# Expert slots as ring jobs between the attention columns, with the gate split over three engines

## The edit

The expert block is taken out of the middle. Its work becomes ring jobs in columns 28 to 81: `turn` (transpose two slots), `up` (one slot's gate and value products into a pair of banks) and `down` (two slots' output products into one bank). For an `up` job VectorE writes half the gate with its bias, x = g/2, then (v + b2) * x; ScalarE takes tanh(x); GpSimd forms the product, tanh times that row plus that row, which is silu(g) * (v + b2). ScalarE reads `down` banks. Slots are stored in fours when their `down` jobs are read; gathers stand in columns 83 to 93, three in each, and their sums three columns later; both batches' output is stored at the end. The product of probabilities and values of a column is one run, after the column's second head, not two halves.

```diff
-MID = GPB * NCOL
-XT0 = 29
+PAIRS = SLOTS // 2
+XS, YS, TH, STORE = 8, 8, 4, 4
+TANH_AFTER = 3
+EXPERT0, EXPERT1 = 28, 82
+GATHER0 = EXPERT1 + 1
-SCATTERS, GATHERS = spread(SCATTER0), spread(MID)
+SCATTERS, GATHERS = spread(SCATTER0, 2), spread(GATHER0, 3)
+def expert_items():
+    out = [("turn", 0)]
+    for p in range(PAIRS):
+        if p + 1 < PAIRS:
+            out.append(("turn", p + 1))
+        out += [("up", 2 * p), ("up", 2 * p + 1)]
+        if p:
+            out.append(("down", p - 1))
+    out.append(("down", PAIRS - 1))
+    return out
+def woven(a, b):
+    out, at = [], 0
+    for i, item in enumerate(b):
+        until = (2 * i + 1) * len(a) // (2 * len(b))
+        out += a[at:until] + [item]
+        at = until
+    return out + a[at:]
...
+        if EXPERT0 <= n < EXPERT1:
+            want = round(len(experts) * sum(width[EXPERT0:n + 1]) / span)
+            here = woven(here, experts[sent:want])
+            sent = want
-        if XT0 <= n < MID:
-            want = SLOTS // 2 * (n + 1 - XT0) // (MID - XT0)
-            here += [("turn", s) for s in range(turned, want)]
...
@@ GpSimd
+            def hidden(s):
+                h, k = hid[:, s % TH], s % 2
+                v, r = v_rows[:, k], ring_at["up", s]
+                pool.wait_ge(ring_done, sum(by_dve[:r + 1]))
+                pool.wait_ge(tanh_done, s + 1)
+                pool.tensor_tensor(h, h, v, ALU.mult).then_inc(turned, 1)
+                pool.wait_ge(turned, s + 1)
+                pool.tensor_tensor(h, h, v, ALU.add).then_inc(hid_done, 1)
...
+                for item in slots[n]:
+                    if item[0] == "up":
+                        hidden(item[1])
@@ ScalarE
-            def gates(s, k):
-                act.wait_ge(up_g, s + 1)
-                act.wait_ge(b1_done, s + 1)
-                for j in range(FJ):
-                    ins = act.activation(silu[:, k, j, :], bank(k, j * SLOT, (j + 1) * SLOT), ACT.Silu,
-                                         bias=b1_e[:, k, j:j + 1], scale=IA1)
-                ins.then_inc(silu_done, 1)
+            def tanh(s):
+                act.wait_ge(halved, FJ * (s + 1))
+                act.activation(hid[:, s % TH], x_half[:, s % 2], ACT.Tanh).then_inc(tanh_done, 1)
...
+                    elif item[0] == "down":
+                        s = 2 * item[1]
+                        if s >= YS:
+                            act.wait_ge(stored, 16 * ((s - YS) // STORE + 1))
+                        ins = act.activation(ys[:, s % YS:s % YS + 2, :].rearrange("p s n -> p (s n)"), bank(b0),
+                                             ACT.Copy)
@@ TensorE
+            def up(s, b0):
...
+                if s % 2 == 0:
+                    expert[s], expert[s + 1] = experts_of(s, 2)
+                e = expert[s]
+                for i in range(2):
                     for j in range(FJ):
-                        dst = bank(2 * i + k, j * SLOT, (j + 1) * SLOT)
+                        dst = bank(b0 + i, j * SLOT, (j + 1) * SLOT)
...
                         pe.matmul(dst, hi, x_hi, start=True, stop=False)
                         pe.matmul(dst, hi, x_lo, start=False, stop=False)
                         mm = pe.matmul(dst, lo, x_hi, start=False, stop=True)
...
-            def prob_values(n, half):
+            def prob_values(n):
...
                 for j in range(G4):
-                    mm = pe.matmul(bank(7, a, z, p0=32 * j, p1=32 * j + HD + 1),
-                                   v_aug[:, tile, G4 * (g % GPB) + j, :], probs[:, n % 3, j, a:z],
+                    mm = pe.matmul(bank(7, at, BANK, p0=32 * j, p1=32 * j + HD + 1),
+                                   v_aug[:, tile, G4 * (g % GPB) + j, :], probs[:, n % 3, j, at:BANK],
                                    start=(kt == 0), stop=(kt == TPC * (c + 1) - 1))
...
-                            if j % 2 == 0 and n >= 2 and n not in (MID, MID + 1):
-                                prob_values(n - 2, j // 2)
+                            if j == 1 and n >= 2:
+                                prob_values(n - 2)
                             run_ring(ring[j])
@@ VectorE
-            def hidden(s, k):
...
-            def output(s, k):
-                dve.wait_ge(down_ready, 2 + s + 1)
-                dve.tensor_copy(ys[:, s, :], bank(4 + k, 0, SH * D)).then_inc(y_done, 1)
...
+            def values_of(s, b0):
+                k = s % 2
+                if s >= 2:
+                    dve.wait_ge(tanh_done, s - 1)
                 for j in range(FJ):
+                    dve.tensor_scalar(x_half[:, k, j], bank(b0, j * SLOT, (j + 1) * SLOT),
+                                      IA1, b1_t[:, j, s:s + 1], ALU.mult, ALU.add).then_inc(halved, 1)
+                if s >= 2:
+                    dve.wait_ge(hid_done, s - 1)
+                for j in range(FJ):
+                    dve.wait_ge(halved, FJ * s + j + 1)
+                    ins = dve.scalar_tensor_tensor(out=v_rows[:, k, j], in0=bank(b0 + 1, j * SLOT, (j + 1) * SLOT),
+                                                   scalar=b2_t[:, j, s:s + 1], in1=x_half[:, k, j],
                                                    op0=ALU.add, op1=ALU.mult)
+                return ins
...
-                for m in GATHERS.get(n - 4, ()):
+                for m in GATHERS.get(n - 3, ()):
                     mix(m)
```

More of the change, by code:

```diff
@@ L98, with spread @@
 NCOL = len(columns(0))
-MID = GPB * NCOL
+PAIRS = SLOTS // 2
+XS, YS, TH, STORE = 8, 8, 4, 4
+TANH_AFTER = 3
 SCATTER0 = 10
-XT0 = 29
-def spread(start):
+EXPERT0, EXPERT1 = 28, 82
+GATHER0 = EXPERT1 + 1
+def spread(start, k):
     out, m, n = {}, 0, start
     while m < TOPK * NT:
-        k = 2 if start < MID else 1
         out[n] = list(range(m, min(m + k, TOPK * NT)))
@@ L114, in spread @@
     return out
-SCATTERS, GATHERS = spread(SCATTER0), spread(MID)
+SCATTERS, GATHERS = spread(SCATTER0, 2), spread(GATHER0, 3)
 SCATTERED = max(SCATTERS) + 1
+assert SCATTERED <= EXPERT0 and max(GATHERS) < NG * NCOL and PAIRS % 2 == 0
 def max_work(item):
@@ L125, in max_work @@
     return (item[-1] + 1) * PART * (2 if item[0] == "max2" else 1) + 150
-ACT_TAKES = ("turn", "aT", "cT")
+ACT_TAKES = ("turn", "aT", "cT", "down")
+DVE_TAKES = ("max1", "max2", "mT", "oT", "wo", "count", "up")
+WIDE = ("max1", "max2", "mT", "up")
 def max_items(g, c):
@@ L168, in schedule @@
     slots = []
-    given = turned = wide = 0
+    experts = expert_items()
+    width = [(BANK - columns(0)[n % NCOL][2] + FIXED) / BANK for n in range(NG * NCOL)]
+    span = sum(width[EXPERT0:EXPERT1])
+    given = sent = wide = 0
     taken = sum(max_work(item) for item in first)
@@ L172, in schedule @@
     for n in range(NG * NCOL):
-        wide += (BANK - columns(0)[n % NCOL][2] + FIXED) / BANK
+        wide += width[n]
         want = group * (RAMP[n] if n < len(RAMP) else LEAD + wide / WIDTH)
@@ L213, in score_banks @@
 def score_banks(slots):
-    last = max(n for n in range(NG * NCOL) if any(item[0] in ("max1", "max2", "mT") for item in slots[n]))
+    last = max(n for n in range(NG * NCOL) if any(item[0] in WIDE for item in slots[n]))
     banks, wide = [], (4, 5, 6, 0, 1)
@@ L231, in build @@
     by_act = [item[0] in ACT_TAKES for item in ring_order]
+    by_dve = [item[0] in DVE_TAKES for item in ring_order]
     def ring_bank(r):
         return 2 * (r % 2) if r < wide_ring else 2
-    mid_ring = len(first) + sum(len(s) for s in slots[:MID])
     qkbuf = nc.dram_tensor("qkbuf", [B, NH, HD, 4 * T], F16).ap()
@@ L317, in build @@
             x_rows = sb("x_rows", [PART, NT, 2 * D], F16, scope)
[L318 to L319 removed]
+        xs = sb("xs", [PART, XS, 2 * SLOT], F16)
+        ys = sb("ys", [PART, YS, SH * D], F32)
+        hid = sb("hid", [PART, TH, FJ, SLOT], F32)
         with ExitStack() as scope:
@@ L412, in build, with wait_taken @@
         out_sem = sem("out_sem")
[L414 to L420, removed]
+        def wait_taken(engine, r):
+            if by_dve[r]:
+                engine.wait_ge(ring_done, sum(by_dve[:r + 1]))
+            if by_act[r]:
+                engine.wait_ge(ring_act, sum(by_act[:r + 1]))
         block = ctx.enter_context(nc.Block())
@@ L469, in store_maxima @@
             def store_maxima(g, c):
-                sp.wait_ge(*taken(ring_at["mT", g, c]))
+                wait_taken(sp, ring_at["mT", g, c])
                 sp.dma_start(maxbuf[g, c].rearrange("s j (i t) -> (s j i) t", t=PART), max_t[:, c, :]
@@ L481, in load_slot, with store_rows @@
                              ).then_inc(slot_in[s % XIN], 16)
+            def store_rows(s):
+                sp.dma_start(ybuf[s * SLOT:(s + STORE) * SLOT, :].rearrange("(h p) d -> p h d", p=PART),
+                             ys[:, s % YS:s % YS + STORE].rearrange("p s (h d) -> p (s h) d", d=D)
+                             ).then_inc(stored, 16)
             ov = out.rearrange("(c t p) d -> c p t d", p=PART, t=TPC)
@@ L487, in store_out @@
                     n = b * CPB + c
```

(109 more changed lines are left out.)

52 lines of the change are left out of this document (13 added, 39 removed).

## The computation

```python
xn = _layernorm(x)                                   # x: (2, 1024, 128)
# attention: 16 heads of 8, causal, with a shared rotary part of 32
scores = einsum('bqhd,bkhd->bhqk', q, k) + einsum('bqr,bkr->bqk', q_rope, k_rope)[:, None]
w = softmax(where(causal, -inf, scores / sqrt(40)))
attn = einsum('bhqk,bkhd->bqhd', w, v).reshape(B, T, 128) @ W_o
# mixture of 8 experts, 2 per token, hidden width 256
topv, topi = top_k(xt @ Wg.T, 2); weight = softmax(topv)
g = einsum('th,efh->etf', xt, W1) + b1
v = einsum('th,efh->etf', xt, W2) + b2
h = silu(g) * v
eo = einsum('etf,ehf->eth', h, W3) + b3
out = x + attn + sum_over_chosen_experts(weight * eo)
```

## The kernel as it stood

| | |
|---|---|
| median of 3 runs | 446.32 us (446.3 to 446.41) |
| the profiled execution | 444.41 us, span 442.6 us |
| TensorE (PE) busy | 378.4 us, 85% of the span |
| its weight loads (PEld) | 201.4 us, 46% |
| VectorE (DVE) busy | 285.2 us, 64% |
| ScalarE (ACT) busy | 242.3 us, 55% |
| GpSimd (POOL) busy | 121.2 us, 27% |
| chain that ended last | PE 58%, DVE 12%, DMA 9%, issue 8%, POOL 6%, ACT 3% |

### One profiled run, no edit

How to read it: one execution, slowest core, us unless ns; L and a number is a source line. 1 busy time by engine, 2 the same in 40 slices (tenths; PEclk the granted TensorE clock), 3 DMA queues, 4 the chain that set the end, 5 groups by cost and what they waited for, 6 DMA issues and landing times.

```text
span 442.6 us, 8971 instructions
## 1 busy us (share of the span) xinstructions
PE 378.4 (85%) x3272; PEld 201.4 (46%) x3273; DVE 285.2 (64%) x597; ACT 242.3 (55%) x426; POOL 121.2 (27%) x149
## 2 busy tenths in 40 slices
PE   0998676868889989993998999989999999988886
PEld 0478232323433433441447888855534334333334
DVE  4786787878898777671664555564679878881010
ACT  1356092426656556772776344363666665767840
POOL 1100362001886850220020000017036537412020
PEclk9999769869999999996899999999999999999995
DMA  8959253710371183267110111229204801101000
GB/s 290 368 215 178 47 112 70 162 22 1 75 183 47 52 187 90 60 136 107 49 47 1 47 47 47 64 81 190 39 7 94 149 17 28 39 2 49 1 25 24
DMA packets 35995, 38.21 MB, mean 86 GB/s; under 512 B 3408, under 2 KB 27608, under 8 KB 35320
## 3 DMA queue, kind: packets, MB, share of 16 engines
q1 hardware_dynamic: 33608, 32.84, 30.8%
q0 software_dynamic: 2048, 4.20, 3.9%
q10 hardware_dynamic: 304, 0.70, 0.4%
HBM read 13.48 MB, written 11.67 MB: 57 GB/s over the span
## 4 chain that ended last, share of the span: by engine, by line
PE 58%; DVE 12%; DMA 9%; issue 8%; POOL 6%; SPq 3%; ACT 3%; DVEq 0%; POOLq 0%; ACTq 0%
PE ps L981 12%; PE ps L1032 9%; PE ps L891 5%; POOL xbuf L591 5%; PE ps L841 5%; DVE maxima L1332 4%; DVE maxima L1327 4%; PE ps L901 3%; PE ps L831 3%; PE ps L832 2%; PE ps L833 2%; PE ps L892 2%; DMA xin<-xbuf 2%; PE ps L958 2%; PE ps L956 2%
## 5 line engine op out<-in xcount | busy, mean ns | idle before, releaser
L732 ACT ACTIVATE probs<-ps 128x512 f32<-128x512 f32 (+1 forms) x304 | 166.4, 577 | 109.4 <-PE ps L1032 104.9
L1327 DVE TENSOR_REDUCE maxima<-ps 128x1 f32<-128x1024 f32 (+3 forms) x128 | 128.8, 1022 | 47.6 <-PE ps L894 46.1
L613 POOL TENSOR_SCALAR_AFFINE_SELECT probs<-probs 128x512 f32<-128x512 f32 x64 | 41.1, 643 | 240.2 <-ACT probs L732 237.3
L981 PE MATMUL ps<-probs,v_aug 128*9 128x256 f32 (+2 forms) x1280 | 90.8, 364 | 5.3 <-ACT o_sb L702 2.5
L1032 PE MATMUL ps<-stack_b 122*128 122x512 f16 (+3 forms) x288 | 79.8, 331 | 0.3 <-ACT probs L732 0.2
L1332 DVE TENSOR_REDUCE maxima<-ps 128x2 f32<-128x256 f32 (+1 forms) x64 | 50.8, 822 | 15.8 <-PE ps L903 15.5
L891 PE MATMUL ps<-stack_b 120*128 120x512 f16 x96 | 37.7, 392 | 10.2 <-DVE maxima L1327 9.8
L981 PEld LDWEIGHTS ps<-probs,v_aug 128*9 128x9 f32 x1280 | 20.7, 88 | 44.9 <-issue 24.0
L675 ACT ACTIVATE silu<-ps,b_e,scales 128x256 f32<-128x256 f32 x48 | 24.5, 560 | 29.7 <-PE ps L833 29.7
L1279 DVE SCALAR_TENSOR_TENSOR hid<-ps,b_t,silu 128x256 f32<-128x256 f32 x48 | 21.0, 480 | 28.8 <-PE ps L841 24.3
L1032 PEld LDWEIGHTS ps<-stack_b 122*128 122x128 f16 x288 | 24.7, 98 | 23.1 <-issue 8.1
(11 more groups left out here) (163 smaller groups left out, 464.9 us busy)
## 6 DMA issues: line engine op xcount, KB each, us to landing
stack_b<-rope_s SPq DMA_DIRECT2D x12, 512.0 KB
xbuf<-zeros SPq DMA_DIRECT2D x1, 3072.0 KB, 21.2
stack_b<-rope_s SPq DMA_DIRECT2D x12, 256.0 KB
xin<-xbuf SPq DMA_DIRECT2D x24, 128.0 KB, 2.4
ybuf<-xs SPq DMA_DIRECT2D x6, 512.0 KB, 3.2
raw<-w SPq DMA_DIRECT2D x2, 1024.0 KB, 8.9
qkbuf<-planes SPq DMA_DIRECT2D x2, 1024.0 KB, 5.4
stack_a<-rope_s SPq DMA_DIRECT2D x6, 256.0 KB, 6.3
```

Source lines behind the costliest of these rows:

```text
L613: pool.affine_select(out=p, in_=p, compare_op=ALU.is_ge, fill=0.0, base=0, pattern=[[0, G4], [1, PART]], channel_multiplier=-1).then_inc(m ...
L732: act.activation(probs[:, n % 3, j0:j0 + heads, at:BANK], bank(sbank[u], 0, heads * width).rearrange("p (j n) -> p j n", j=heads), ACT.Exp ...
L981: mm = pe.matmul(bank(7, a, z, p0=32 * j, p1=32 * j + HD + 1), v_aug[:, tile, G4 * (g % GPB) + j, :], probs[:, n % 3, j, a:z], start=(kt = ...
L1327: ins = dve.tensor_reduce(maxima[:, g % 2, j, i:i + 1], ps[:, b0 * BANK:b0 * BANK + (i + 1) * PART], AX.X, ALU.max)
```

## On the chip

Run time went up by 13.9%.

The change makes the kernel slower: 508.47 us (507.1 to 509.98) against 446.31 us (446.12 to 446.41), a ratio of 1.1394 (95% interval 1.1354 to 1.1434), or 62 us more. The profiled execution took 507.42 us, with a span of 505.7 us against 442.6.

What follows compares the result with a forecast made beforehand. TensorE was taken to bound the kernel where the change acts, busy 59.53 of 64.00 us from 227 to 291 us. The terms summed as 446.3 - 6 - 8 - 6 - 5 + 5 + 3 = about 429 us, range 412 to 445.

Steps and rivals of the forecast that it cites:

- I count 5 us: At the PSUM ring: VectorE's four passes hold a bank longer, so TensorE waits at some of 24 expert jobs; 5 us lost.
- "3 us" for the gathers: Last 13 columns: the 32 gathers at 1009 ns now stand between the masks; 3 us lost.
- "About 6 us" saved on the block's filling, draining and register loads: Expert block, 227 to 291 us: its filling, draining and register loads disappear, while matrix work moves; about 6 us gained.
- "About 8 us" for running the whole value product at once: Product of probabilities and values: each of 64 splits removed gives back at least 0.12 us; about 8 us gained.
- "6 us" for the transpositions' wait on their loads: Transposes, spread over 54 columns instead of 19, no longer outrun loads; the 7.13 us xin wait mostly goes; 6 us gained.
- "5 us" of idle spots: Late in the run: TensorE's idle spots take perhaps 5 us more of the expert products.
- The way to slower that was named: Ring chain of VectorE, tanh, GpSimd: 1.3 us more lost per 24 jobs gives back 31 us, near 460; slower 0.13.

## Looking back

### Why the prediction was wrong

The prediction was 429 us (412 to 445), faster with a chance of 0.84; the kernel took 508.47 us against 446.31.

**The main cause.** TensorE works in order, and each small job that it hands to another engine goes to one of two pairs of PSUM banks; it cannot start a job before the job two places earlier has been read. Woven in, each of 24 expert jobs keeps both banks of a pair for 1.78 us of VectorE's passes. Another 24 jobs, which transpose tokens or make expert outputs, keep a pair for 1.0 or 0.6 us of ScalarE's reading, and 22 of these reads begin only 0.6 to 1.3 us after the job, behind exponentials. Between such a job and the next but one the order often gives TensorE less other work than that, so it stands still: from column 28 to 81 it is not busy for 59.7 us instead of 18.8, with nearly the same busy time (219.7 against 215.7 us), and 35.0 us of this are row-maxima jobs that wait for those readers. With VectorE's passes cut to an eighth of their width the kernel took 489.76 us, 18.7 us less; with two thirds of ScalarE's reads cut it took 498.65 us, 9.8 us less; with both, and with constants in place of the loaded expert numbers, 473.06 us, 35.4 us less. That is more than half of the 62.2 us.

**The step that failed most: "I count 5 us" for TensorE's waits at these banks.** The mechanism was named and put too low, by a factor of about six, for VectorE and ScalarE together (18.7 + 9.8 = 28.5 us). The 1.9 us of VectorE's time for one expert job was read rightly from the width and the mean of the old passes. But the 5 us were worked out from nothing that the prediction shows; missing is the comparison of those 1.9 us with the work that TensorE has between a job and the next but one: in the wait looked at, 0.7 us, one maxima job and the scores beside it. ScalarE's reads between its exponentials were not counted at all.

**"3 us" for the gathers, which now stand in the last 13 columns.** They cost 19.4 us: without gathers and sums the kernel took 489.03 us, and the last columns 46.3 us as against 66.7 with them and 47.8 before the change. The 32 gathers at 1.0 us, with 0.3 us between two, are 42 us behind the last store, in the same order as the masks. Leaving out those masks alone gave back only 7.4 us, because VectorE's last attention rows then stood behind the sums that wait for gathers. Before the change the gathers ran under earlier columns, and the value products waited 2.1 us for masks in the whole kernel.

**"About 6 us" saved on the block's filling, draining and register loads.** The block's 2.20 us for a slot were TensorE's work, and work that only moves saves nothing: of the 64 us around the block TensorE was busy for 93%, so only 4.5 us were idle. The register loads did not go either. With constant expert numbers, beside the two cuts above, 6.9 us more came off by difference, which is uncertain by several us; TensorE's idle time before the gate products fell from 7.4 to 1.8 us. So the twelve loads inside the columns cost about as much as the term meant to save.

**"About 8 us" for running the whole value product at once.** Put alone into the kernel before, it gave 444.85 us against 445.21, nothing measurable, though the products' busy time fell from 90.8 to 82.0 us. TensorE's busy time fell by 5.9 us in all and the span by nothing: busy time on a busy engine is not yet time on the path. What the whole product is worth inside the changed kernel was not run.

**"6 us" for the transpositions' wait on their loads, "5 us" of idle spots.** The wait that the prediction saw, 6.8 us near 200 us, did go as it said. But the first transposition moved up into column 28, ahead of the landing of the scattered tokens, and TensorE, in order, stood still for 7.2 us before it; before, the first transposition came 10.2 us into column 28 and waited 0.5 us. So nothing was left of the gain. Idle spots to fill were scarce: over these columns and the block TensorE was not busy for 18.8 us, 7.3 of which waited for those loads.

**The way to slower that was named** (late expert jobs hold back maxima, exponentials and masks; near 460 us) was the right side for the right reason in its first link, VectorE, and still 48 us short. Its other link, tanh and GpSimd's two products, did nothing visible: both ran in full while narrowed VectorE passes alone gave back the 18.7 us, and in the middle TensorE waited for a GpSimd mask for only 1.9 us in all.

**What stays open.** The cuts to the bank reads and register loads give 35.4 us and the gathers 19.4, together 54.8 of 62.2 us, if the two add up, which was not run. The rest was not isolated. The narrowed passes still hold the banks for 0.85 us, a third of ScalarE's reads was left as it was, and a narrowed read still stands behind exponentials; with all cuts TensorE still waited 5.8 us for VectorE's passes and 10.1 us for ScalarE's reads, so part of the rest should be more of the same.

### What to carry to other kernels

Before work is woven into a pipeline, count TensorE's work between a handed-over job and the one that needs its banks again, and compare it with the time until the reader is done: what is short is lost once per job, however idle the reader is on average. If TensorE is already busy both in the block and around it, weaving has only the idle spots to win. A job that is moved up must not come ahead of the data that it reads, for an in-order engine then waits with all that stands behind it. And what depends on the last product (here store, gather and sum) should not be pushed to the end, nor share an in-order engine with something that the end needs.

### What the runs showed of the hardware

A VectorE pass has a large fixed part. From 256 to 32 columns, an eighth, the gate pass fell from 540 to 306 ns and the value pass from 476 to 241 ns (kernel with narrowed passes, groups by shape):

```profile
L1300 DVE TENSOR_SCALAR x_half<-ps,scales,b_t 128x32 f32<-128x32 f32 x44 | 11.6, 306 | 32.5 <-PE ps L895 32.5
L1306 DVE SCALAR_TENSOR_TENSOR v_rows<-ps,b_t,x_half 128x32 f32<-128x32 f32 x44 | 8.8, 241 | 0.0
```

These lengths overlap: in the timelines above two gate passes of 256 columns take 1.00 us and two value passes 0.87 us, so the second starts 0.46 and 0.39 us after the first; with 32 columns it is about 0.22 and 0.16 us. All four passes hold the banks for 1.78 us at 256 columns and 0.85 us at 32. By our estimate from these two, a straight line, some 0.7 us of the 1.78 do not depend on the width. The Trainium skill, page "VectorE: DVE Perf Modes", section on the TRN2 errata, gives 120 cycles plus the columns at 0.96 GHz for a pass from PSUM to SBUF, by our estimate 392 ns for 256 columns and 158 ns for 32. The trace agrees for the distance between value passes; the gate passes are some 70 ns further apart, and a row of the profile is longer than either distance.

Tanh among exponentials costs no table load: the changed kernel has two loads of 1283 ns, at the square root and at the first exponential, against four before, where silu stood between. The Trainium skill, page "ScalarE: Activation LUTs", section "Table sets: the hidden batching unit", lists both functions in one set; the trace agrees.

The idle end also shows in the clock. Over the last columns of the changed kernel TensorE's granted clock was 0.72 of full speed: it was at the lower of its two levels (1.2 GHz) from 454.4 to 468.1 us and from 481.7 us to the end, and in the 5.0 us before the first fall TensorE had been busy for 2.6 us. With the gathers left out the mean was 0.92, and only the last 7.7 us were at the lower level; before the change it was 0.89.
